# Delta through DRAM to four partition groups, and C with one load per direction

### Which function is being tuned?

```python
x = silu(causal_conv(x, conv_w, conv_b))
xdbl = jnp.einsum('bld,ed->ble', x, xp_w)
...
delta = jax.nn.softplus(jnp.einsum('blr,dr->bld', dt, dt_w) + dt_b)
A = -jnp.exp(A_log)
...
def step(h, inp):
    u_t, d_t, B_t, C_t = inp
    dA = jnp.exp(d_t[..., None] * A)
    h = dA * h + (d_t * u_t)[..., None] * B_t[:, None, :]
    y = jnp.einsum('bdn,bn->bd', h, C_t)
    return (h, y)
...
y = selective_scan(x, delta, A, Bm, Cm, D)
y = y * silu(z)
```

### What was edited?

For each direction, delta is stored once to a scratch in DRAM (256 KB) and read back with four loads, one per slice, each of which puts the same 32 rows on all four partition groups (256 KB written); before there were 16 copies of 64 KB from SBUF to SBUF. C of a direction comes with one load of 1 MB in place of four of 256 KB. Both directions' stores are issued ahead of the first direction's loads; the second direction's loads stay where its copies were. ScalarE may overwrite delta when the store has landed, and no longer waits for the copies; the other semaphore counts follow from the number of transfers.

```diff
@@ scratch and semaphores
+    delta_all = nc.dram_tensor("delta_scratch", [2, P, TOK], F32).ap()
...
+            def store_delta(m, d):
+                sp.wait_ge(delta4_loaded[d][SLICES - 1], m * 16)
+                sp.sem_inc(deltas_over)
+                sp.dma_start(delta_all[d], delta[:, d, :]).then_inc(delta_stored[d], 16)
+
             def spread_delta(m, d):
+                sp.wait_ge(delta_stored[d], m * 16 + 16)
                 for h in range(SLICES):
-                    for c in range(SLICES):
-                        sp.dma_start(delta4[32 * c:32 * c + 32, d, h, :],
-                                     delta[32 * h:32 * h + 32, d, :]).then_inc(delta4_loaded[d][h], 16)
+                    rows = delta_all[d, STEP * h:STEP * h + STEP, :].unsqueeze(0).to_broadcast([SLICES, STEP, TOK])
+                    sp.dma_start(delta4[:, d, h, :], rows).then_inc(delta4_loaded[d][h], 16)
...
             def load_c(m, par, d):
                 sp.wait_ge(c_stored, m * 32 + 32)
-                for c in range(SLICES):
-                    rows = c_all[par, d, 4 * c:4 * c + 4, :].rearrange("n t -> (n t)")
-                    sp.dma_start(Cb[32 * c:32 * c + 32, d, :, :, :].rearrange("p n s t -> p (n s t)"),
-                                 rows.partition_broadcast(32)).then_inc(c_loaded[d], 16)
+                rows = c_all[par, d].rearrange("(c n) t -> c (n t)", c=SLICES).unsqueeze(1).to_broadcast([SLICES, 32, 4 * TOK])
+                sp.dma_start(Cb[:, d, :, :, :].rearrange("p n s t -> p (n s t)"), rows).then_inc(c_loaded[d], 16)
...
                 if t.has1:
                     sp.wait_ge(delta_made, n + 2)
+                    sp.sem_inc(deltas_over)
+                    for d in range(2):
+                        store_delta(n + 1, d)
                     spread_delta(n + 1, 0)
-                    sp.wait_ge(c_loaded[1], n * 64)
+                    sp.wait_ge(c_loaded[1], n * 16)
                     store_c(n + 1, 1 - t.par)
                     sp.wait_ge(exp_done, n * 32 + 32)
                     spread_delta(n + 1, 1)
...
             def read_dpre(o, m, d, old):
                 act.wait_ge(dpre_ready, m * 2 + d + 1)
                 if old:
-                    for h in range(SLICES):
-                        act.wait_ge(delta4_loaded[d][h], m * 64)
+                    act.wait_ge(delta_stored[d], m * 16)
```

More of the change, by code:

```diff
@@ L115, in build @@
         zeros_ready = sem("zeros_ready")
+        delta_stored = [sem(f"delta_stored_{d}") for d in range(2)]
         delta4_loaded = [[sem(f"delta4_loaded_{d}_{h}") for h in range(SLICES)] for d in range(2)]
@@ L131, in build @@
         tiles_over = sem("tiles_over")
+        deltas_over = sem("deltas_over")
         hc_used = sem("hc_used")
@@ L350, in start @@
                 sp.wait_ge(delta_made, n0 + 1)
+                sp.sem_inc(deltas_over)
+                for d in range(2):
+                    store_delta(n0, d)
                 for d in range(2):
@@ L653, in exps @@
                 if nh == 0:
-                    act.wait_ge(delta4_loaded[d][h], (n + 1) * 64)
+                    act.wait_ge(delta4_loaded[d][h], (n + 1) * 16)
                 step = delta4[:, d, h, :].rearrange("p (s t) -> p s t", s=SEQS)[:, :, 1:L]
@@ L1054, in mulc @@
                 if unit % 8 == 0:
-                    pool.wait_ge(c_loaded[d], n * 64 + 64)
+                    pool.wait_ge(c_loaded[d], n * 16 + 16)
                 pool.wait_ge(scan_done, n * UNITS + unit + 1)
```

### What did one profiled run look like?

How to read it: one execution, slowest core, us unless ns; L and a number is a source line. 1 busy time by engine, 2 the same in 40 slices (tenths; PEclk the granted TensorE clock), 3 DMA queues, 4 the chain that set the end, 5 groups by cost and what they waited for, 6 DMA issues and landing times.

```text
span 30717.8 us, 1385445 instructions
## 1 busy us (share of the span) xinstructions
PE 26059.6 (85%) x615700; PEld 14515.8 (47%) x615700; DVE 25452.3 (83%) x14889; ACT 16799.3 (55%) x25555; POOL 22962.0 (75%) x9284
## 2 busy tenths in 40 slices
PE   7888878888888878888788887888978888788897
PEld 4445444444444444444444454444544454444454
DVE  7888778887788887888778888788887888778887
ACT  5555455554555545555455554555545555455554
POOL 6777767787677876778767877678867787677886
PEclk8887778887778877878778877788877888777887
DMA  3333433334333343443433334343343333433434
GB/s 78 88 87 86 88 83 88 88 88 91 82 87 88 87 92 82 91 89 86 87 86 88 88 88 85 87 92 88 86 88 88 87 89 88 84 88 86 89 88 85
DMA packets 1631138, 2677.22 MB, mean 87 GB/s; under 512 B 516736, under 2 KB 911504, under 8 KB 1485200
## 3 DMA queue, kind: packets, MB, share of 16 engines
q1 hardware_dynamic: 1625488, 2586.82, 38.4%
HBM read 1343.26 MB, written 167.77 MB: 49 GB/s over the span
## 4 chain that ended last, share of the span: by engine, by line
PE 47%; issue 18%; DVE 16%; SPq 6%; ACT 6%; DMA 3%; POOL 2%; DVEq 0%; ACTq 0%; POOLq 0%
PE pb L474 21%; PE py L487 10%; DVE big L852 8%; PE pre L436 6%; SPq L311 5%; DVE Bm L891 3%; PE py L495 2%; ACT big L656 2%; POOL big L1058 2%; PE pt L440 2%; PE pt L445 2%; DMA delta<-delta 2%; PE pre L428 2%; DVE delta L881 2%; PE pc L452 1%
## 5 line engine op out<-in xcount | busy, mean ns | idle before, releaser
L1058 POOL TENSOR_TENSOR big<-big,Cb 128x1024 f32<-128x1024 f32 x8192 | 21007.4, 2588 | 6154.6 <-DMA Cb<-c_scratch 3762.5
L852 DVE TENSOR_TENSOR_SCAN big<-big,pb 128x1024 f32<-128x1024 f32 x8192 | 18525.4, 2275 | 3561.6 <-PE pb L474 3498.2
L474 PE MATMUL pb<-Bm,duT 32*32 32x128 f32 x524288 | 11489.7, 312 | 2771.9 <-DVE big L852 1599.7
L656 ACT ACTIVATE big<-delta,A_s 128x508 f32<-128x508 f32 x16384 | 10534.2, 706 | 4676.3 <-DMA delta<-delta 4632.4
L474 PEld LDWEIGHTS pb<-Bm,duT 32*32 32x32 f32 x524288 | 8825.8, 118 | 7774.7 <-issue 7722.5
L487 PE MATMUL py<-big,sum_s 128*32 128x256 f32 x65536 | 5408.4, 457 | 169.4 <-POOL big L1058 148.4
L487 PEld LDWEIGHTS py<-big,sum_s 128*32 128x32 f32 x65536 | 1934.5, 124 | 3447.1 <-issue 2551.3
L428 PE MATMUL pre<-xw,conv_w 128*128 128x512 f32 x4096 | 2356.2, 658 | 108.1 <-DMA xw<-in_x_dram 92.8
L891 DVE TENSOR_TENSOR Bm<-pt,sum_s 128x2048 f32<-128x2048 f32 x1024 | 2315.9, 2262 | 84.5 <-PE pt L445 84.5
L689 ACT ACTIVATE tmp<-pre,chan_s 128x512 f32<-128x512 f32 x1024 | 701.9, 685 | 2450.8 <-PE pre L436 2450.6
L436 PE MATMUL pre<-u,dt_w 128*128 128x512 f32 x2048 | 1983.1, 1069 | 66.0 <-ACT delta L690 60.3
(11 more groups left out here) (92 smaller groups left out, 14056.7 us busy)
## 6 DMA issues: line engine op xcount, KB each, us to landing
delta<-delta SPq DMA_DIRECT2D x16384, 64.0 KB, 2.0
Cb<-c_scratch SPq DMA_DIRECT2D x4096, 256.0 KB, 6.8
xw<-in_x_dram SPq DMA_DIRECT2D x512, 128.0 KB, 5.8
acc_scratch<-ostage SPq DMA_DIRECT2D x512, 128.0 KB, 2.5
xw<-xT_scratch SPq DMA_DIRECT2D x512, 128.0 KB, 5.6
big<-acc_scratch SPq DMA_DIRECT2D x32, 2048.0 KB, 26.6
xin<-in_x_dram SPq DMA_DIRECT2D x256, 128.0 KB, 6.7
xT_scratch<-xout SPq DMA_DIRECT2D x256, 128.0 KB, 6.2
```

Source lines behind the costliest of these rows:

```text
L474: mm = pe.matmul(to[32 * c:32 * c + 32, :, STEP * k:STEP * k + STEP], duT[r:r + 32, d, k, 32 * h:32 * h + 32], Bm[r:r + 32, d, k, 4 * c:4 ...
L656: act.activation(decay[:, d, h, :, nh, 1:L], step, ACT.Exp, scale=A_s[:, o, h, nh:nh + 1]).then_inc(exp_done, 1)
L852: dve.tensor_tensor_scan(hid[:, unit % 8, :], a, pb[:, unit % 2].rearrange("p s t -> p (s t)"), 0.0, ALU.mult, ALU.add).then_inc(scan_done, 1)
L1058: pool.tensor_tensor(v, v, Cb[:, d, :, 2 * sp:2 * sp + 2, :].rearrange("p n s t -> p s n t"), ALU.mult).then_inc(mulc_done, 1)
```

### How long did it take before?

| | |
|---|---|
| time, median of 3 | 30877.99 us |
| the profiled execution: its time, span | 30719.47 us, 30717.8 us |
| granted TensorE clock, mean | 0.796 of full speed |
| busy: PE, DVE, POOL, ACT | 85%, 83%, 75%, 55% |
| DMA engines busy, moved | 38.4% (queue 1), 87 GB/s |
| chain that ended last: PE, issue, DVE | 47%, 18%, 16% |
| the same: SPq, ACT, DMA, POOL | 6%, 6%, 3%, 2% |

### What was expected?

The kernel was taken as bound tile by tile, about 55 us each, by VectorE's scans and the TensorE products feeding them; 512 x 0.6 us, 0.3 ms, added to the time before gave 31200 us, range 30400 to 31850.

### Faster or slower?

The edit cost 8.2% of the run time.

| | before | after |
|---|---|---|
| time, median of 4 runs each | 30903.12 us | 33450.04 us |
| ratio, 95% interval | | 1.0821 (1.0800 to 1.0842) |
| the profiled execution: its time, span | 30719.47, 30717.8 us | 33447.36, 33445.5 us |
| granted TensorE clock, mean | 0.796 | 0.768 |
| busy: PE, DVE, POOL, ACT | 85, 83, 75, 55% | 80, 77, 68, 50% |

8.2% slower; 2547 us over 512 tiles are 5.0 us a tile. The work is the same (615,700 matmuls in both), the transfers of queue 1 move a tenth more (2854.09 against 2586.82 MB), and yet the DMA engines are busy for a smaller share.

The account below looks back on a forecast made before the run.

Parts of the forecast that it names:

- the direction: Sign forecast for the whole kernel: slower, chance 0.55, against faster 0.34 and within 0.2% 0.11.
- The trip: Store and load through DRAM ahead of slice 0: slice 0 about 7 us after delta, not 3.9; copy to duT 12.1, not 10.0.
- 0.6 us a tile: Part of the copy to duT's 2.1 us delay counted as lost time; over 512 tiles, 0.3 ms.
- every second tile already waits: At the copy to duT, the second kind of tile already waits: TensorE 1.35 us, the scan behind it 1.76 us.
- 3 us at the best: Landing time claimed for a load of delta from DRAM, besides 0.7 us to issue it.
- The queue is freed: Removing 12 of 16 delta and 3 of 4 C issues per direction lets next tile's C issue some 8 us sooner.
- GpSimd's wait for C isn't what ends the tile: At the tile's end: much of GpSimd's 3762.5 us wait for C should go, but nothing is counted for it.

### Why the direction was right and the time far outside the range

The forecast was 31200 us (30400 to 31850); measured were 33450.04 us, 1.0821 times the time before.

**The main cause is that delta's first direction reaches ScalarE later, on a path where TensorE then stands, and TensorE's work takes longer at a lower granted clock.** With nothing changed but a store of that direction whose landing the copies wait for, the kernel took 1.0551 times the time before; with delta through DRAM, read back with 16 loads of 32 partitions, and C in four loads as before, 1.0558; with only the second direction, for which ScalarE waited 19.0 us in all, through DRAM 1.0002. So a delay by itself costs some 5.5 of the 8.2 points. By undoing one part after the other, the rest is: 1.6 points for reading delta back with four loads whose source has 4 as its slowest dimension (1.0720 against 1.0558), and 1.0 for C in one load (1.0821 against 1.0720, each against the kernel before measured beside it). How the cost grows with the delay stays open. From the end of VectorE's delta to the start of the next copy to duT, the mean over all 512 tiles of each trace was 10.1 us before, 11.6 us with the 16 loads, 12.6 us with the store put in and 13.2 us in the change; the second and the third cost the same.

- *The trip takes delta's slice 0 from 3.9 to about 7 us, and the copy to duT from 10.0 to about 12.1 us.* The mechanism was right and the sizes near for the 16 loads of 32 partitions: 5.9 and 11.3 us. In the change they were 8.5 and 13.6 us. The forecast gave a load 3 us at the best, for which no row stands: from the first load's issue to ScalarE's start it took 5.7 us in the change and 3.9 us with the 16 loads.
- *Of 2.1 us of delay, 0.6 us a tile count, because every second tile already waits.* This is the step that failed: the term was mis-sized, and no row gives the 0.6 us (half of the tiles at the full 2.1 us would be 1.05 us a tile). With the 16 loads the copy came only 1.3 us later in the tile looked at, 1.5 us in the mean of all, and the kernel lost 32283.79 - 30621.18 = 1663 us, 3.2 us a tile. Before, TensorE waited for the copy 173 times in 512 tiles, a third of them and not half, 154.3 us in all; then 492 times, 771.1 us. The forecast had let one waiting tile of two looked at stand for all. The wait is only a part: TensorE's busy time for the same 615,700 matmuls rose from 26059.6 to 26922.6 us, the mean granted clock fell from 0.796 to 0.771, and in the tile looked at the clock stood at 0.50 for 25 us behind a stand of 1.49 us. (The kernel before has stretches at 0.50 too, one of 16 us in the tile looked at, so the totals count and not the tile.) 617 us of added wait and 863 us of added busy time come to 1480 us, where the profiled spans differ by 1563 us. That the wait is what lowers the clock is not shown: with delta read back by four loads and C as before TensorE waited longer for the copy, 1340.6 us, at a higher mean clock, 0.785. How much of the busy time would go if TensorE were kept at work during the wait was not tried.
- *The queue is freed, C is issued some 8 us sooner, and much of GpSimd's wait for C goes.* The first half came: in the tiles looked at C was issued 27.2 us after delta's first transfer before, and 18.2 us after it in the change. The second failed: GpSimd's wait rose from 3762.5 to 5079.1 us, and TensorE's wait for GpSimd from 148.4 to 2016.4 us. The forecast counted issues and took it that a load lands as the loads of before did. With a source of 4 rows the one load took 18.9 us from issue to GpSimd's start when delta was left as it was (22.7 us in the change, behind delta's loads); the same load with 16 rows in its source took 8.5 us, near the 7.8 us of the four loads before, and the DMA share while C was under way was 1.02 in place of 0.30. The Trainium skill, page "DMA: Bandwidth & Descriptors", section "Why a DMA increments its semaphore by 16 and not by 1", states that the number of engines is the largest k up to 16 that divides the slowest dimension of both access patterns; its "Rules for kernel authors" name a leading broadcast of c copies as confining a transfer to at most c engines. By that rule a source of 4 gets 4 engines of 16, a share of 0.25, and the trace's 0.30 (with other transfers under way) and 1.02 agree.
- *GpSimd's wait for C isn't what ends the tile, so its going counts nothing.* Right for the kernel before: with the second direction alone through DRAM that wait fell to 3060.7 us and the time stayed. It doesn't hold the other way: with C in the one load from 4 rows, delta left as it was, the kernel took 1.1426 times the time before.

The parts don't add. C in one load costs 14.3% where delta is copied within SBUF, and 1.0% where delta already comes late. In the tiles looked at, C is issued 25.7 us after delta's first transfer in the first case, behind 32 copies, and 18.2 us after it in the second; TensorE's wait for GpSimd was 4494.2 us in the first and 2016.4 us in the second. That a tile which waits for delta gives C more time to land is argued from these numbers and was not tested by itself.

### What carries over to other kernels?

Fewer transfers are no gain if each is split worse: look at the slowest dimension of both sides of a transfer before its size and its issues, and read the DMA share of the stretch where it is alone. Before a trip through DRAM is put on a path, see who stands at its end; a wait of TensorE that showed 173 times in 512 tiles showed 492 times after a mean delay of 1.5 us, and with it TensorE's busy time for the same matmuls rose by 863 us, at a mean granted clock of 0.771 in place of 0.796. A trip for data that is needed later (here the second direction) was free (1.0002).

### What was not expected of the hardware?

- A large load that moves at a DMA share of 0.30 holds the queue that issues, and transfers that have nothing to do with it. In the kernel after, the issue of a 128 KB load took 5.68 us in the median, before 0.41 us, and its landing 20.8 us, before 6.7 us. With C in one load from 4 rows and delta as before the issue took 8.41 us, with 16 rows in the source 0.40 us. In this order, the issues (ns: shortest, median, longest):

```profile
L334 SPq DMA_DIRECT2D xin<-in_x_dram x256: 372/5678/8466, 84.9 to 31092.3; - x128
L328 SPq DMA_DIRECT2D xin<-in_x_dram x256: 372/409/1299, 84.7 to 28560.2; - x128
L326 SPq DMA_DIRECT2D xin<-in_x_dram x256: 372/8414/10331, 84.9 to 32465.1; - x128
L327 SPq DMA_DIRECT2D xin<-in_x_dram x256: 372/401/1417, 84.8 to 29561.1; - x128
```

- With delta read back by 16 loads, the granted clock fell to 0.50 behind a stand of TensorE of 1.49 us and 11 us in which it had been busy for 8.27 us, and stayed there for 25 us of uninterrupted work.
